# Reordering the routing's products against the dense ones, and moving two of twelve dense experts behind the last slot, in a gated attention and mixture-of-experts block

### Which function is being tuned?

```python
def _L0_xattn_ref(h, adj_raw, Wq, Wk, gamma_raw):      # h: 4 x 256 x 64, adj_raw: layernorm(x), 4 x 256 x 256
    sim = jnp.einsum('bhnd,bhmd->bnm', Q, K) / (jnp.sqrt(jnp.float32(d)) * H)
    threshold = jax.lax.top_k(sim, 76)[0][:, :, -1:]
    A = jax.nn.sigmoid(sim) * (sim >= threshold)
    A = (A + jnp.swapaxes(A, -1, -2)) * 0.5
    return (1.0 - gamma) * adj_raw + gamma * A

def _L0_ffn_ref(z, Wr, br, w1, b1, w2, b2, Wp1, bp1, Wp2, bp2):    # 12 experts, top 3, hidden 640
    probs = jax.nn.softmax(z @ Wr + br)
    top_vals, top_idx = jax.lax.top_k(probs, 3)
    ew = jax.nn.softmax(top_vals)
    for e in range(12):
        sel = top_idx == e
        w_e = jnp.sum(jnp.where(sel, ew, 0.0)) / jnp.maximum(sel.sum(), 1)
        h = jax.nn.relu(z @ w1[e] + b1[e]) @ w2[e] + b2[e]
        out = out + sel.any(axis=-1)[..., None] * (w_e * h)
    pooled = out.mean(axis=1)
    phi = jax.nn.sigmoid(jax.nn.relu(pooled @ Wp1 + bp1) @ Wp2 + bp2)
    return out * (1.0 - (phi > 0.7)[:, :, None] * 0.8)

x = x + tanh(g_xattn) * _L0_xattn_ref(ctx, _layernorm(x), Wq, Wk, gamma)
x = x + tanh(g_ffn) * _L0_ffn_ref(_layernorm(x), ...)
```

### What was edited?

TensorE's list from the first dense product to the first slot is put in another order, with ScalarE's to match: sum 1 comes after two dense experts' second products instead of four, sum 2, the turned fourth batch and the routes come among experts 4 to 7 instead of 5 to 9, and no relu stands between the shifted logits and the exponential. Ten dense experts (FRONT) run ahead of the slots; the other two run around the last slot's second product and are added from PSUM. Their hidden results are numbered after the slots' (`job_of`). The weights are turned after slot 8; the bias products stand between the last two dense second products. The first tile's statistics are moved forward a little in VectorE's list; more warm-up matmuls (`keep_warm`) stand ahead of the first normalised rows, fewer behind the last slot.

```diff
+FRONT = 10
+TURN_WEIGHTS = 8
...
-        y_dense = sb("y_dense", [P, E, D])
+        y_dense = sb("y_dense", [P, FRONT, D])
...
+        weightT_ps = ps[:, 4, 2 * P:4 * P].rearrange("p (a t) -> p a t", a=2)
+        bias_ps = [ps[:, bank, :].rearrange("p (h d) -> p h d", h=HALVES) for bank in (0, 1, 4, rows_bank)]
...
+        def job_of(e):
+            return e if e < FRONT else SLOTS + e
...
-            for b in range(B):
+            for b in (1, 2, 3, 0):
                 load_sum(even_sum_sb, 0, b, even_loaded)
...
+                settled(nc.gpsimd.tensor_scalar(var_eps[:, tiles], mv[:, tiles, 1], EPS, None, ALU.add))
                 nc.gpsimd.tensor_scalar(neg_mean[:, tiles], mv[:, tiles, 0], -1.0, None, ALU.mult)
-                settled(nc.gpsimd.tensor_scalar(var_eps[:, tiles], mv[:, tiles, 1], EPS, None, ALU.add))
...
             def dense_second(e):
-                pe.wait_ge(hidden_relu, e + 1)
-                if e >= 1:
+                pe.wait_ge(hidden_relu, job_of(e) + 1)
+                if e >= FRONT:
+                    pe.wait_ge(y_ready, SLOTS - 1 + e - FRONT)
+                elif e >= 1:
                     pe.wait_ge(y_copied, e)
+                to = y_ps[e - FRONT if e >= FRONT else 0]
...
-            keep_warm(7, 5)
+            keep_warm(rows_bank, 14)
             turn_normed(0)
             pe.wait_ge(sims_kept, B - 1)
             dense_first(0)
             dense_first(1)
-            route(0)
             dense_second(0)
             dense_first(2)
             dense_second(1)
+            pe.wait_ge(first_step, 1)
+            sum_both(1)
             dense_first(3)
             dense_second(2)
             dense_first(4)
             dense_second(3)
-            pe.wait_ge(first_step, 1)
-            sum_both(1)
+            turn_normed(1)
             dense_first(5)
+            route(0)
+            pe.wait_ge(sum_scaled, 1)
+            sum_both(2)
+            route(1)
             dense_second(4)
             dense_first(6)
             dense_second(5)
-            turn_normed(1)
-            dense_first(7)
-            route(1)
-            dense_second(6)
-            pe.wait_ge(sum_scaled, 1)
-            sum_both(2)
-            dense_first(8)
             pe.wait_ge(sum_scaled, 2)
             turn_masked(B - 1, last_masked)
-            dense_second(7)
             turn_normed(2)
+            dense_first(7)
             route(2)
             turn_normed(3)
             route(3)
-            dense_first(9)
-            dense_second(8)
+            dense_second(6)
+            dense_first(8)
...
-            dense_first(10)
-            dense_second(9)
-            dense_first(11)
+            dense_second(7)
+            dense_first(9)
...
-            dense_second(10)
-            dense_second(11)
+            dense_second(8)
+            dense_second(9)
...
+                if s == TURN_WEIGHTS:
+                    pe.wait_ge(weights_known, 2)
+                    for n in range(2):
+                        last = nc.tensor.transpose(weightT_ps[:, n, :],
+                                                   pair_weight[:, n].rearrange("p b e -> p (b e)"), ident[:])
+                    last.then_inc(weight_turned, 1)
+            dense_first(FRONT)
             second_product(SLOTS - 1, expert_of(SLOTS - 1))
-            pe.wait_ge(weights_known, 2)
-            pe.wait_ge(rows_copied, SLOTS)
-            for n in range(2):
-                last = nc.tensor.transpose(weightT_ps[:, n, :],
-                                           pair_weight[:, n].rearrange("p b e -> p (b e)"), ident[:])
-            last.then_inc(weight_turned, 1)
-            keep_warm(4, 2)
+            dense_first(FRONT + 1)
+            dense_second(FRONT)
             pe.wait_ge(late_loaded, 16 * 8)
             pe.wait_ge(weightT_copied, 1)
+            pe.wait_ge(rows_copied, SLOTS)
             for b in range(B):
                 for half in range(HALVES):
                     last = nc.tensor.matmul(bias_ps[b][:, half, :], pair_weightT[b * 32:b * 32 + E, half, :],
                                             b2_rows[b * 32:b * 32 + E, :], start=True, stop=True)
                 last.then_inc(bias_done, 1)
-            pe.wait_ge(y_ready, SLOTS)
-            keep_warm(2, 20)
+            dense_second(FRONT + 1)
+            keep_warm(6, 16)
...
             hidden(2)
             keep_output(1)
+            measure(1)
             hidden(3)
             keep_output(2)
+            normalise(1)
             hidden(4)
             keep_output(3)
-            measure(1)
+            copy_turned(1)
             hidden(5)
+            measure(2)
             keep_output(4)
             hidden(6)
-            normalise(1)
+            normalise(2)
             keep_output(5)
-            copy_turned(1)
+            copy_turned(2)
             hidden(7)
-            keep_output(6)
-            measure(2)
-            hidden(8)
-            normalise(2)
-            keep_output(7)
-            copy_turned(2)
             copy_turned(3)
-            hidden(9)
             act.wait_ge(shifted, 1)
             nc.scalar.activation(probs, logits, ACT.Exp).then_inc(exp_done, 1)
-            keep_output(8)
+            keep_output(6)
             act.wait_ge(mix_shifted, 1)
             nc.scalar.activation(mix[:], mix[:], ACT.Exp).then_inc(mix_exp_done, 1)
-            hidden(10)
+            hidden(8)
+            keep_output(7)
+            hidden(9)
+            keep_output(8)
             keep_output(9)
-            hidden(11)
-            keep_output(10)
-            keep_output(11)
...
+                if s == TURN_WEIGHTS + 1:
+                    act.wait_ge(weight_turned, 1)
+                    nc.scalar.copy(pair_weightT[:], weightT_ps).then_inc(weightT_copied, 1)
+            hidden(FRONT)
+            hidden(FRONT + 1)
...
-                        if b == 1 and j == 2:
-                            first_mean(0)
-                            first_mean(1)
...
                         nc.vector.max(top8[:, r, :], work_sb[:, r, :]).then_inc(topk_step, 1)
+                        if b == 1 and j == 1:
+                            first_stats(half)
...
                     if b == 1 and j == 1:
-                        first_stats(0)
-                        first_stats(1)
+                        first_mean(0)
+                        first_mean(1)
...
-            for b in range(B):
+            for b in range(1, B):
                 rows = even_sum_sb[:, b * HALVES:(b + 1) * HALVES, :]
                 dve.wait_ge(bias_done, b + 1)
                 dve.wait_ge(even_loaded[b], 16)
                 nc.vector.tensor_add(rows, rows, bias_ps[b]).then_inc(bias_added, 1)
+                if b == 1:
+                    add_dense(FRONT)
+                    add_dense(FRONT + 1)
+            dve.wait_ge(dense_step, E)
+            dve.wait_ge(even_loaded[0], 16)
+            rows = even_sum_sb[:, 0:HALVES, :]
+            nc.vector.tensor_add(rows, rows, bias_ps[0]).then_inc(bias_added, 1)
+            dve.wait_ge(bias_added, B)
```

More of the change, by code:

```diff
@@ L217, in flamingo_block @@
         y_ps = [ps[:, 2, 0:D], ps[:, 3, 0:D]]
[L218 to L222, removed]
+        weightT_ps = ps[:, 4, 2 * P:4 * P].rearrange("p (a t) -> p a t", a=2)
+        bias_ps = [ps[:, bank, :].rearrange("p (h d) -> p h d", h=HALVES) for bank in (0, 1, 4, rows_bank)]
+        pool_ps = ps[:, 5, 0:KT * B].rearrange("p (k b) -> p k b", k=KT)
+        phi_h_ps = ps[:, 0, 0:B]
+        phi_ps = ps[:, 1, 0:B]
         ctx_loaded = sem("ctx_loaded")
@@ L620, in dense_first @@
                 if e >= 2:
-                    pe.wait_ge(hidden_relu, e - 1)
+                    pe.wait_ge(hidden_relu, job_of(e) - 1)
                 for c in range(HT):
@@ L628, in dense_second @@
             def dense_second(e):
-                pe.wait_ge(hidden_relu, e + 1)
-                if e >= 1:
+                pe.wait_ge(hidden_relu, job_of(e) + 1)
+                if e >= FRONT:
+                    pe.wait_ge(y_ready, SLOTS - 1 + e - FRONT)
+                elif e >= 1:
                     pe.wait_ge(y_copied, e)
+                to = y_ps[e - FRONT if e >= FRONT else 0]
                 for c in range(HT):
-                    last = nc.tensor.matmul(y_ps[0], hT_sb[:, e % 2, c, :], w2_sb[:, e, c, :], start=(c == 0),
+                    last = nc.tensor.matmul(to, hT_sb[:, e % 2, c, :], w2_sb[:, e, c, :], start=(c == 0),
                                             stop=(c == HT - 1))
@@ L725, in first_product @@
                 pe.wait_ge(w1_ready, s + 1)
-                pe.wait_ge(hidden_relu, E + s - 1)
+                pe.wait_ge(hidden_relu, FRONT + s - 1)
                 for c in range(HT):
@@ L734, in second_product @@
             def second_product(s, e):
-                pe.wait_ge(hidden_relu, E + s + 1)
+                pe.wait_ge(hidden_relu, FRONT + s + 1)
                 if s == 0:
-                    pe.wait_ge(y_copied, E)
```

(41 more changed lines are left out.)

### What did one profiled run look like?

The page is one execution under the profiler, slowest core; times in us unless marked ns, Lnnn a source line. Parts: engine busy times, 40 slices in busy tenths (PEclk is TensorE's granted clock), DMA queues, the critical chain, the costliest instruction groups (busy, mean ns, idle before and its releaser), DMA issues.

```text
span 296.5 us, 5246 instructions
## 1 busy us (share of the span) xinstructions
PE 255.9 (86%) x1632; PEld 226.7 (76%) x1632; DVE 134.2 (45%) x415; ACT 108.7 (37%) x334; POOL 113.2 (38%) x141
## 2 busy tenths in 40 slices
PE   8625299999959499699999999999999999999771
PEld 4301199999948388699999999999999999998360
DVE  0899999995030482413224243242231322311264
ACT  4781223356460412343443424424334243342000
POOL 8340230027150002406465564654645546434200
PEclk9955569999985959899999999999999999999965
DMA  6799999901011000302433434424333243431824
GB/s 177 269 371 370 370 369 369 345 21 35 2 35 35 0 2 1 88 2 37 72 53 56 64 49 69 53 55 71 42 69 55 53 67 47 68 35 18 197 89 141
DMA packets 27368, 32.05 MB, mean 108 GB/s; under 512 B 4194, under 2 KB 23246, under 8 KB 27342
## 3 DMA queue, kind: packets, MB, share of 16 engines
q1 hardware_dynamic: 21197, 23.33, 23.4%
q0 software_dynamic: 6144, 8.39, 18.5%
HBM read 23.33 MB, written 8.39 MB: 107 GB/s over the span
## 4 chain that ended last, share of the span: by engine, by line
PE 55%; POOL 12%; issue 12%; DVE 11%; ACT 5%; DMA 5%; SPq 1%; DVEq 0%; POOLq 0%
PE ps L729 16%; PE ps L742 13%; PE ps L624 11%; PE ps L634 7%; POOL zT_all L420 3%; POOL sum_of_even_slots L512 3%; POOL sum_of_odd_slots L512 3%; DVE work_sb L1039 3%; DVE top L1053 2%; DMA x_sb<-in_x_dram 2%; PE ps L612 2%; PE ps L718 1%; DMA a_sb<-sum_of_even_slots 1%; DMA sum_of_even_slots<-shared,scatter_idx 1%; PE ps L597 1%
## 5 line engine op out<-in xcount | busy, mean ns | idle before, releaser
L729 PEld LDWEIGHTS ps<-shared,slot_w 128*128 128x128 f32 x640 | 77.9, 195 | 4.5 <-ACT shared L947 3.0
L729 PE MATMUL ps<-shared,slot_w 128*128 128x128 f32 x640 | 78.4, 279 | 2.7 <-ACT shared L947 2.7
L742 PE MATMUL ps<-w_sb,shared 128*128 x320 | 74.2, 379 | 0.0
L742 PEld LDWEIGHTS ps<-w_sb,shared 128*128 128x128 f32 x320 | 58.4, 190 | 6.6
L1236 DVE TENSOR_SCALAR shared<-ps,weight 128x256 f32<-128x256 f32 x32 | 15.5, 484 | 95.7 <-PE ps L742 95.7
L954 ACT ACTIVATE shared<-ps,b1T 128x128 f32<-128x128 f32 x160 | 44.8, 371 | 13.3 <-issue 10.9
L420 POOL DMA_INDIRECT zT_all<-normed_rows,gather_idx x32 | 32.0, 999 | 38.2 <-DVE gather_idx L1184 28.7
L512 POOL DMA_INDIRECT sum_of_even_slots<-shared,scatter_idx x16 | 25.4, 1586 | 39.6 <-DVE shared L1236 37.9
L947 ACT COPY shared<-ps 128x256 f32<-128x256 f32 x32 | 11.9, 372 | 77.5 <-PE ps L718 77.5
L624 PE MATMUL ps<-zT_all,w_sb 128*128 128x128 f32 x240 | 35.2, 313 | 0.8 <-ACT zT_all L898 0.8
L512 POOL DMA_INDIRECT sum_of_odd_slots<-shared,scatter_idx x16 | 25.3, 1580 | 27.5 <-DVE shared L1236 27.5
(11 more groups left out here) (183 smaller groups left out, 183.9 us busy)
## 6 DMA issues: line engine op xcount, KB each, us to landing
w_sb<-in_L_ffn_w_dram SPq DMA_DIRECT2D x24, 640.0 KB, 11.3
x_sb<-in_x_dram SPq DMA_DIRECT2D x1, 1024.0 KB, 5.8
sum_of_even_slots<-zeros SPq DMA_DIRECT2D x1, 1024.0 KB, 7.6
sum_of_odd_slots<-zeros SPq DMA_DIRECT2D x1, 1024.0 KB, 9.8
normed_rows<-x_sb SPq DMA_DIRECT2D x8, 128.0 KB, 1.7
out_dram<-x_sb SPq DMA_DIRECT2D x4, 256.0 KB, 2.3
a_sb<-sum_of_even_slots SPq DMA_DIRECT2D x3, 256.0 KB, 4.1
zT_all<-sum_of_odd_slots SPq DMA_DIRECT2D x3, 256.0 KB, 4.7
```

What stands on the lines that cost most here:

```text
L729: last = nc.tensor.matmul(hT_ps[odd][:, c, :], slot_w1[:, odd, k * HID + c * P:k * HID + (c + 1) * P], zT_sb[:, k, :], start=(k == 0), sto ...
L742: last = nc.tensor.matmul(y_ps[s % 2], hT_sb[:, s % 2, c, :], w2_flat[:, bass.ds(e * (HT * D) + c * D, D)], start=(c == 0), stop=(c == HT ...
```

### What were the times without the change?

| | |
|---|---|
| time, median of 3 | 296.39 us (296.03 to 298.42) |
| profiled execution, its own time | 298.5 us |
| its span | 296.5 us |
| mean granted TensorE clock | 0.899 of full speed |
| busy: TensorE, its weight loads | 255.9 us (86%), 226.7 us (76%) |
| busy: VectorE, GpSimd, ScalarE | 134.2, 113.2, 108.7 us |
| chain that ended last, by engine | PE 55%, POOL 12%, issue 12%, VectorE 11%, ScalarE 5%, DMA 5% |

### Faster or slower?

Run time went down by 6.6%.

The kernel takes 277.62 us (median of 4, 276.99 to 280.21) against 297.4 us of the kernel before beside it. The ratio is 0.9345, with a 95% interval of 0.9257 to 0.9433: 19.5 us less. The profiled execution spans 276.0 us against 296.5 us; the mean granted TensorE clock is 0.939 instead of 0.899, TensorE is busy 90% of the span instead of 86%.

What follows compares the result with a forecast made beforehand. The routing chain, not any engine's total, was taken to set the end of the stretch from fourth-batch selection to first slot. Sum: 296.4 - 20 (front) + 0.4 (slots) + 3.2 (tail), so 280 us, range 273.5 to 286.5.

Steps and rivals of the forecast that it cites:

- The sums would run as soon as their data are ready: Routing: sum 1 near 47 to 50 us, sum 2 near 61 to 65, fourth batch turned at 71 to 75 instead of 81.
- The exponential would follow its logits directly: Softmax on ScalarE: logits end near 80 to 84 instead of 93.4 us, and the first exponential follows directly.
- Fewer products ahead of the token sum: End of routing: two products instead of three precede the token sum, which starts near 92 to 97 us.
- The front's sum: Up to the first slot: 17 to 22 us gained, including up to 3 us of slack from earlier normalisation and more warm-up.
- The tail pays: Behind the last slots: late products, bias and additions put the first slot-sum addition near 286 against 282.39 us, 3.6 us later.
- the turned weights: In the slots: they stay at 4.61 us each, and the turned weights add 0.4 us.
- a warmer clock: In the tail: a warmer clock takes perhaps 1 us off the 3.6 us cost.
- More warm-up ahead of the first dense products: Start of the front: with the earlier normalisation, more warm-up adds up to 3 us of slack.

### Why was the prediction right?

The forecast was 280 us, faster, by a front that gains about 20 us and a tail that pays about 3 us; the time came out at 277.62 us, a gain of 19.5 us (ratio 0.9345).

The main cause is the order. In the kernel before, TensorE and ScalarE take their work in program order, and data that were ready stood behind dense products that nobody waited for. With the new order, all twelve experts still ahead of the slots, the kernel took 284.42 us against 298.03 us, a gain of 13.9 us. With the old order and the two experts moved it took 292.99 us, a gain of 5.8 us. Together that is the whole gain within the intervals; both kernels also hold the earlier statistics of the first tile, which let the first dense products start 1.0 to 1.4 us earlier and were not run alone.

The token sum, the small products that give each slot the numbers of its tokens, starts 22.8 us earlier (91.65 instead of 114.45 us). Of this, 8.0 us come because the turned fourth batch is taken up earlier (73.74 instead of 81.71 us), 4.5 us on the way from there to the shifted logits (7.9 instead of 12.4 us), 6.0 us because the exponential no longer waits behind a relu and its table load, and 4.4 us on the way from it to the token sum (10.0 instead of 14.4 us).

The steps, each as predicted and as measured:

- **The sums would run as soon as their data are ready.** The sum of batch 1 (the second of four) with its transpose, ready near 45 us before and run at 60.61 us, was put at 47 to 50 us and ran at 49.15 us. The turned fourth batch was put at 71 to 75 us; VectorE took it up at 73.74 us, its wait cut from 11.10 to 3.23 us. The logits, put at 80 to 84 instead of 93.4 us, ended at 81.0 us. Right.
- **The exponential would follow its logits directly.** Before, it stood behind a relu and its own table load, from shifted logits at 94.1 us to an exponential at 100.08 us. Now it runs at 81.67 us, with no wait left: the table load of 1.28 us runs while the last route does. When one relu was put back ahead of it, the exponential moved from 81.67 to 88.78 us and the time to 286.1 us, ratio 0.9603. That one place in ScalarE's list costs about 8 us, some 3 of them because two dense products were granted the lower clock there (4.09 and 3.98 instead of 2.40 us). The Trainium skill, page "ScalarE: Activation LUTs", section "What ACT_TABLE_LOAD costs", gives about 1.28 us for the load, and this trace agrees; the drain of about 1.38 us that it adds to each switch does not show here, since the load began 0.02 us after the copy ahead of it had ended.
- **Fewer products ahead of the token sum.** It was put at 92 to 97 us and ran at 91.65 us, just ahead of that; its inputs were ready at 91.6 us.
- **The front's sum was too small.** Forecast was 17 to 22 us; the first slot's first product starts 22.5 us and the second's 24.2 us earlier. The token sum's own 22.8 us lie just above the range, and 1.6 us were not counted: the first slot's first product took 4.13 us at the lower clock before and takes 2.50 us now. The granted clock stayed at 1.00 from 42.6 to 262 us, where it had been 0.78 to 0.84 from 78 to 132 us, behind TensorE's gaps. With warm-up matmuls put into three of those gaps, the old order gained 5.6 us (2.8 to 8.5), so the clock is a real part of the gain (and of the new order's 13.9 us), but not most of it: VectorE still waited 11.05 us for the fourth batch, and the one execution granted as high a mean clock as the kernel after (0.943) still took 289.56 us.
- **The tail pays.** The late products, the bias and their additions were put at 3.6 us; the way from the last slot but one to the first slot-sum addition grew by 3.56 us. With the two experts' late products left out it shrank by 2.96 us, and the loading of the even sum became what ended it. The slots were to take 0.4 us more for the turned weights; from the second slot's first product to the scaling of the last slot but one they took 0.2 us more (143.33 instead of 143.10 us). The 1 us that a warmer clock was to give back, of which the forecast's sum took only 0.4 off, did not come: from the first slot-sum addition to the end it is 13.99 us, 14.11 us before.
- **More warm-up ahead of the first dense products** was to give, with the earlier statistics, up to 3 us. The statistics gave 1.1 us (the products start at 35.38 instead of 36.46 us); the warm-up gave nothing: the first two experts' first products took 7.38 us, 7.34 us before.

That the time came closer to the forecast than the parts did is luck. From trace to trace the front gave 24.2 us where the sum had 20, and the whole 20.5 us where it had 16.4. But the sum set off from the median of 296.4 us, while its steps were walked in an execution that took 298.5 us; those 2.1 us hid half of the 4.1 us by which the gain was put too low.

### What carries over to other kernels?

Where engines take their work in program order, read for each small step of a routing chain when its inputs were ready and when it ran; what stands between is the price of its place, and filler work may be moved behind it at no cost in work. Look at the lightly busy engines as well: one relu of 1.4 us ahead of an exponential cost about 8 us, because it waited for a product. Filler moved to where an engine only kept itself warm is not free: there it stood ahead of the last needed product and took 3.56 us, which the front repaid here because it gained some 6.5 us by the move.

### What did the runs show of the hardware?

The first warm-ups did not carry over. With 14 instead of 5 of them the granted clock was 0.71 from 27 to 35.3 us (0.50 from 27 to 37 us before), and 1.00 right behind them, from 31.75 to 33.5 us. But TensorE then stood idle for 1.77 us ahead of turning the first normalised rows and 0.77 us ahead of the first dense product, and the first dense products ran at 0.50, half speed, until 41 us (0.61 over 35.3 to 42.6 us).

The same list of work was not always granted the same clock. Up to the last slot the kernel without the late experts has TensorE's list of the kernel after, and TensorE stood idle for 0.96 and 0.68 us ahead of the last turned rows and the last route, against 1.08 and 0.68 us. Yet the dense second product behind them took 3.88 us there and 2.40 us in the kernel after, and from 78 to 86 us the granted clock was 0.79 there and 1.00 here. TensorE's busy time was higher at the lower clock, 7.33 against 6.51 of 8 us, with fewer matmuls run (40 against 50): a busy share read without the clock misleads. Why the grants differ is open. The four executions of the kernel after were granted 0.950, 0.948, 0.939 and 0.935 in the mean and took 276.99, 277.26, 277.97 and 280.21 us.

The last scattering DMA took 5.4 us from issue to landing when the loads of the even sum had been issued 0.55 us ahead of it, and 5.2 us with the old order and the same tail (0.54 us ahead). It took 3.7 us before, when they came 1.7 us behind it. It did not end the tail here: VectorE went from the bias additions to the first slot-sum addition without a wait.
